# The gated delta rule in 16-token chunks, with the state carried by TensorE

## The edit

A chunk has 16 tokens, so a sequence has 128. Keys are scaled by running products of the decays. TensorE makes the products of keys with keys and queries in 32x32 tiles of the array, ScalarE copies them out of PSUM, and they go through DRAM into lanes (chunk, head). There VectorE solves the triangular system, one column after the other, while GpSimd multiplies for the second table (`delta_fold`, four units of 512 tokens). In `delta_chain` the state of eight heads is a block-diagonal 128x128 tile. For each chunk and each of two tiles TensorE reads it with keys and queries, VectorE adds what was prepared from inside the chunk, TensorE adds the outer products to the state seeded in PSUM by ScalarE, and VectorE decays and masks it into SBUF. Output rows go through DRAM token by token, and the output stage transposes them. `delta_chunks`, `delta_recurrence` and their helpers are removed.

```diff
-QUARTERS = P // (B * HEADS)
-JQ = 16 // QUARTERS
-SPAN = 64
-CHUNK = 8
-CHUNKS = SPAN // CHUNK
-PARTS = P // BH
-UNIT = 128
-UNITS = T // PARTS // UNIT
-MIX = 0
-K_OUT = MIX + CHUNK * CHUNK
-FOLDED = K_OUT + CHUNK * HD
-K_IN = FOLDED
-Q_IN = K_IN + CHUNK * HD
-DECAY = Q_IN + CHUNK * HD
-RECORD = DECAY + 1
+CHUNK = 16
+CHUNKS = T // CHUNK
+PARTS = 8
+UNIT = BLK
+UNITS = T // UNIT
+UNIT_CHUNKS = UNIT // CHUNK
+UNIT_PAIRS = UNIT_CHUNKS // 2
+LANE_CHUNKS = UNIT_CHUNKS // PARTS
+ROW_TILES = 4
...
+                def decays():
+                    alpha, beta = (ab[:, w].rearrange("p (m t) -> p m t", t=CHUNK) for w in range(2))
+                    read, write, query = (tables[:, w].rearrange("p (m t) -> p m t", t=CHUNK) for w in (K_READ, K_WRITE, Q_READ))
+                    nc.vector.memset(kept[:, :, 0], -1.0).then_inc(kept_step, 1)
+                    dve.wait_ge(ab_loaded, 2 * 16)
+                    for t in range(CHUNK):
+                        dve.wait_ge(kept_step, t + 1)
+                        nc.vector.tensor_tensor(kept[:, :, t + 1], kept[:, :, t], alpha[:, :, t], ALU.mult).then_inc(kept_step, 1)
+                    dve.wait_ge(kept_step, CHUNK + 1)
+                    nc.vector.tensor_scalar(query, kept[:, :, 1:], -1.0, None, ALU.mult).then_inc(tables_step, 1)
+                    nc.vector.tensor_copy(read, kept[:, :, 0:CHUNK]).then_inc(tables_step, 1)
+                    dve.wait_ge(tables_step, 1)
+                    nc.vector.reciprocal(write, query).then_inc(tables_step, 1)
+                    dve.wait_ge(tables_step, 3)
+                    nc.vector.tensor_tensor(write, write, beta, ALU.mult).then_inc(tables_step, 1)
+                    nc.vector.tensor_copy(ends[:], query[:, :, CHUNK - 1]).then_inc(tables_step, 1)
...
+                def store_gram(k):
+                    n, tile = STEPS[k]
+                    sp.wait_ge(gram_copied, k + 1)
+                    for g in range(4):
+                        for half in range(2):
+                            at = slice(g * 32 + half * C, g * 32 + (half + 1) * C)
+                            for w in range(2):
+                                source = products[at, k % 2].rearrange("s a r (h w t) -> s (a r h) w t", h=2, w=2)[:, :, w, half * C:(half + 1) * C]
+                                sp.dma_start(dram["delta_gram"][n, w, tile, g * 2 + half].rearrange("a h s t -> s (a h) t"), source
+                                             ).then_inc(gram_stored[k % 2], 16)
...
+                def products_of(k):
+                    n, tile = STEPS[k]
+                    pe.wait_ge(moving_ready, (k + 1) * 4)
+                    if k >= 1:
+                        pe.wait_ge(gram_copied, k)
+                    for a in range(TILES):
+                        for g in range(4):
+                            at = a * 4 + g
+                            for r in range(ROW_TILES):
+                                part = slice(32 * r, 32 * r + 32)
+                                mm = nc.tensor.matmul(gram[32 * g:32 * g + 32, r, a], k_write[part, n % 2, tile, tokens(at, 32)],
+                                                      moving[part, k % 2, at].rearrange("p h w t -> p (h w t)"), start=True, stop=True,
+                                                      tile_position=(32 * r, 32 * g))
+                    mm.then_inc(gram_ready, 1)
...
+                def mix_product(n, u):
+                    if u == C - 2:
+                        pool.wait_ge(mix_masked, n + 1)
                     else:
+                        pool.wait_ge(m_sum, n * (C - 1) + C - 2 - u)
+                    size = C - u
+                    terms = m_terms[:, 0:LANE_CHUNKS * size * size].rearrange("p (c r t) -> p c r t", c=LANE_CHUNKS, r=size)
+                    nc.gpsimd.tensor_tensor(terms, folded[:, n % 2, :, u:, C + u:].rearrange("p c t r -> p c r t"),
+                                            lanes[:, n % 2, 0, :, u, u:].unsqueeze(2).broadcast_to([P, LANE_CHUNKS, size, size]), ALU.mult
+                                            ).then_inc(m_product, 1)
...
+                def t_product(n, u):
+                    size = C - 1 - u
+                    if n or u < C - 2:
+                        dve.wait_ge(t_step, n * T_STEPS + 2 * (C - 2 - u))
+                    nc.vector.tensor_tensor(t_view(size), folded[:, n % 2, :, u + 1:, u + 1:C].rearrange("p c t r -> p c r t"),
+                                            lanes[:, n % 2, 0, :, u, u + 1:].unsqueeze(2).broadcast_to([P, LANE_CHUNKS, size, size]), ALU.mult
+                                            ).then_inc(t_step, 1)
+                def t_sum(n, u):
+                    dve.wait_ge(t_step, n * T_STEPS + 2 * (C - 2 - u) + 1)
+                    nc.vector.tensor_reduce(folded[:, n % 2, :, u, u + 1:C], t_view(C - 1 - u), AX.X, ALU.add).then_inc(t_step, 1)
+                def mix_sum(n, u):
+                    size = C - u
+                    dve.wait_ge(m_product, n * (C - 1) + C - 1 - u)
+                    nc.vector.tensor_reduce(folded[:, n % 2, :, u, C + u:],
+                                            m_terms[:, 0:LANE_CHUNKS * size * size].rearrange("p (c r t) -> p c r t", c=LANE_CHUNKS, r=size),
+                                            AX.X, ALU.add).then_inc(m_sum, 1)
+                def fold(n):
+                    begin(n)
+                    for u in range(C - 2, -1, -1):
+                        t_product(n, u)
+                        if u < C - 2:
+                            mix_sum(n, u + 1)
+                        t_sum(n, u)
+                    mix_sum(n, 0)
...
+                def load(n):
+                    slot = n % 2
+                    if n >= 2:
+                        sp.wait_ge(inner_ready, (n - 1) * UNIT_PAIRS)
+                        sp.wait_ge(sums_ready[0], (n - 1) * UNIT_CHUNKS)
+                        sp.wait_ge(sums_ready[1], (n - 1) * UNIT_CHUNKS)
+                    for tile in range(CT):
+                        sp.dma_start(folded[:, slot, tile], dram["delta_folded"][n, tile].rearrange("p a h u t -> (h u) (p a) t")
+                                     ).then_inc(loaded[slot], 16)
+                        for w, place in enumerate((ROWS_K, ROWS_V)):
+                            for head in range(HEADS // CT):
+                                at = tile * P + head * HD
+                                sp.dma_start(rows[head * C:(head + 1) * C, slot, tile, :, w],
+                                             dram["delta_rows"][place, tokens(n), at:at + HD].rearrange("(c s) i -> s c i", s=C)
+                                             ).then_inc(loaded[slot], 16)
+                        for odd in range(2):
+                            at = 32 * (2 * odd + tile)
+                            sp.dma_start(k_write[at:at + C, slot],
+                                         dram["delta_rows"][ROWS_WRITE, tokens(n), tile * P:(tile + 1) * P]
+                                         .rearrange("(m o s) d -> s m o d", o=2, s=C)[:, :, odd]).then_inc(loaded[slot], 16)
+                def store(half):
+                    for tile in range(CT):
+                        sp.wait_ge(errors_ready[tile], (half + 1) * HALF * 2)
+                    slot = half % 2
+                    for odd in range(2):
+                        for tile in range(CT):
+                            at = 32 * (2 * odd + tile) + C
+                            sp.dma_start(dram["delta_o"][half * HALF * 2 * C:(half + 1) * HALF * 2 * C, tile * P:(tile + 1) * P]
+                                         .rearrange("(m o t) d -> t m o d", o=2, t=C)[:, :, odd],
+                                         errors[at:at + C, slot * HALF:(slot + 1) * HALF]).then_inc(stored[slot], 16)
...
+                def inner_products(chunk):
+                    pair, odd = divmod(chunk, 2)
+                    n, in_unit = divmod(chunk, UNIT_CHUNKS)
+                    at = in_unit % PARTS * LANE_CHUNKS + in_unit // PARTS
+                    if not odd:
+                        pe.wait_ge(loaded[n % 2], (n // 2 + 1) * UNIT_LOADS)
+                        pe.wait_ge(expanded_ready, (pair + 1) * CT)
+                        if pair >= 1:
+                            pe.wait_ge(inner_copied, pair)
+                    for tile in range(CT):
+                        to = 32 * quadrant(chunk, tile)
+                        mm = nc.tensor.matmul(inner_sum[to:to + 32, 0:2 * P], folded[:, n % 2, tile, at], expanded[:, pair % EXPANDED, tile, odd],
+                                              start=True, stop=True, tile_position=(0, to))
+                    if odd:
+                        mm.then_inc(inner_ready, 1)
+                def turn(pair):
+                    pe.wait_ge(inner_copied, pair + 1)
+                    if pair >= 1:
+                        pe.wait_ge(reads_ready, pair * 2)
```

(143 more changed lines are left out.)

738 lines of the change are left out of this document (264 added, 474 removed).

## What the kernel has to compute

```python
def step(S, inp):
    qt, kt, vt, at, bt = inp
    v_hat = jnp.einsum('bij,bi->bj', S, kt)
    err = vt - v_hat
    S = at[:, None, None] * S + bt[:, None, None] * (kt[:, :, None] * err[:, None, :])
    o = jnp.einsum('bij,bi->bj', S, qt)
    return (S, o)
S0 = jnp.zeros((BH, DK, DV), x.dtype)
_, O = lax.scan(step, S0, (Q.swapaxes(0, 1), Kh.swapaxes(0, 1), V.swapaxes(0, 1), alpha.T, beta.T))
O = O.transpose(1, 0, 2).reshape(Bx, H, Tx, DV)
O = O * lax.rsqrt(jnp.mean(O * O, -1, keepdims=True) + EPS) * rms_w[None, :, None, :]
g = jax.nn.sigmoid(jax.nn.silu(x @ Wgd) @ Wgu).reshape(Bx, Tx, H, DV).transpose(0, 2, 1, 3)
O = (O * g).transpose(0, 2, 1, 3).reshape(Bx, Tx, H * DV)
return O @ Wo
```

## Where the time went without the edit

| | before |
|---|---|
| median of 3 runs | 1540.71 us (1539.86 to 1542.27) |
| the profiled execution's own time | 1543.77 us |
| its span (slowest core, first to last instruction) | 1542.0 us |
| cores | 1527.0 to 1542.0 us |
| VectorE / TensorE / GpSimd / ScalarE busy | 1059.3 / 978.5 / 532.3 / 631.2 us |
| DMA packets, those under 512 B | 67314, 27872 |

### Its profile

The page is one execution under the profiler, slowest core; times in us unless marked ns, Lnnn a source line. Parts: engine busy times, 40 slices in busy tenths (PEclk is TensorE's granted clock), DMA queues, the critical chain, the costliest instruction groups (busy, mean ns, idle before and its releaser), DMA issues. The chain is left out here.

```text
span 1542.0 us, 15775 instructions; the slowest of 8 cores (1527.0 to 1542.0 us)
## 1 busy us (share of the span) xinstructions
PE 978.5 (63%) x4090; PEld 504.3 (33%) x4090; DVE 1059.3 (69%) x2858; ACT 631.2 (41%) x1405; POOL 532.3 (35%) x646
## 2 busy tenths in 40 slices
PE   4799500002556655555568568889964899888845
PEld 2334200002556655555553223235211222222211
DVE  4627858977999999999945745347896555555233
ACT  3376822002333333333334356333760544455503
POOL 0003429954666666666620011225570000000002
PEclk8799855555777777777779679989985999999968
DMA  4000391077676767667601010010004433332030
GB/s 115 11 27 7 103 146 24 0 167 198 143 150 154 162 145 165 143 152 162 142 18 55 1 34 1 1 52 1 1 1 101 94 89 78 86 93 63 21 97 14
DMA packets 67314, 123.88 MB, mean 80 GB/s; under 512 B 27872, under 2 KB 49264, under 8 KB 61680
## 3 DMA queue, kind: packets, MB, share of 16 engines
q1 hardware_dynamic: 66704, 122.75, 34.9%
q0 software_dynamic: 512, 0.02, 0.0%
HBM read 82.32 MB, written 20.73 MB: 67 GB/s over the span
## 5 line engine op out<-in xcount | busy, mean ns | idle before, releaser
L2181 PE MATMUL delta_scan_sums<-delta_scan_o_terms,main_identity 128*128 128x128 f32 x1536 | 252.2, 343 | 354.2 <-POOL delta_scan_o_terms L2252 354.2
L2181 PEld LDWEIGHTS delta_scan_sums<-delta_scan_o_terms,main_identity 128*128 128x128 f32 x1536 | 246.1, 257 | 360.9 <-POOL delta_scan_o_terms L2252 360.9
L1362 DVE TENSOR_REDUCE att_heads_maxima<-att_heads_peek 128x1 f32<-128x1024 f32 x119 | 145.7, 1224 | 115.0 <-PE att_heads_peek L1271 115.0
L1346 ACT ACTIVATE att_heads_probs<-att_heads_scores 128x1024 f32<-128x1024 f32 x128 | 130.6, 1024 | 156.5 <-PE att_heads_scores L1293 156.4
L2276 DVE TENSOR_REDUCE delta_scan_banks<-delta_scan_s_terms 128x16 f32<-128x144 f32 x512 | 131.3, 300 | 22.3 <-ACT delta_scan_s_terms L2208 21.7
L1293 PE MATMUL att_heads_scores<-att_heads_q,att_heads_k 128*128 128x512 f16 (+1 forms) x512 | 134.6, 387 | 2.8 <-DVE att_heads_maxima L1362 2.8
L2272 DVE TENSOR_REDUCE delta_scan_banks<-delta_scan_terms 128x8 f32<-128x136 f32 x512 | 126.6, 291 | 0.1
L2248 POOL TENSOR_TENSOR delta_scan_o_terms<-delta_scan_state_copy,delta_first_records 128x256 f32<-128x256 f32 x128 | 88.2, 689 | 86.7 <-ACT delta_scan_state_copy L2212 82.0
L2248 POOL TENSOR_TENSOR delta_scan_o_terms<-delta_scan_state_copy,delta_kept_first 128x256 f32<-128x256 f32 x128 | 88.2, 689 | 81.4 <-ACT delta_scan_state_copy L2212 77.1
L1397 POOL DMA_DIRECT2D att_heads_q<-att_heads_shift_row x16 | 8.5, 532 | 281.9 <-DVE att_heads_shift_row L1374 281.9
L1271 PE MATMUL att_heads_peek<-att_heads_k,att_heads_q 112*128 112x512 f16 x238 | 72.8, 387 | 51.0 <-DVE att_heads_maxima L1362 25.7
(11 more groups left out here) (272 smaller groups left out, 1989.6 us busy)
## 6 DMA issues: line engine op xcount, KB each, us to landing
delta_kept_first<-delta_record SPq DMA_DIRECT2D x16, 1796.0 KB, 10.8
delta_first_records<-delta_record SPq DMA_DIRECT2D x16, 1796.0 KB, 10.7
att_heads_k<-att_hel_k SPq DMA_DIRECT2D x96, 128.0 KB, 2.4
delta_record<-delta_first_records SPq DMA_DIRECT2D x32, 224.5 KB, 9.7
ffn_experts<-in_expert SPq DMA_DIRECT2D x2, 2056.0 KB
att_o<-att_heads_out_copy SPq DMA_DIRECT2D x16, 256.0 KB, 2.4
att_heads_q<-att_hel_q SPq DMA_DIRECT2D x96, 32.0 KB, 1.9
att_heads_k<-att_dot_k SPq DMA_DIRECT2D x48, 64.0 KB, 2.3
```

Of the source, the lines that this page charges most:

```text
L1346: nc.scalar.activation(probs[:, t % PROBS], scores[:, t % 2], ACT.Exp, scale=LOGIT_SCALE).then_inc(probs_ready, 1)
L1362: nc.vector.tensor_reduce(maxima[:, tile, part:part + 1], flat(peek_place(g)), AX.X, ALU.max).then_inc(peek_read, 1)
L2181: mm = nc.tensor.matmul(sums[:, 0:COLUMNS], c["identity"][:], o_terms[:, slot, e].rearrange("p m j t -> p (m j t)"), start=e == 0, stop=e ...
```

## Expected

VectorE's serial recurrence and the tables ahead of it were taken as the bound, 569 us on the path. Solve 165, first load 50, chain 295 and output and gate tables 10 make 520, 49 less: 1492 us, range 1395 to 1595.

## On the chip

The kernel now needs 5.9% more time.

The kernel became slower: 1636.28 us, the median of 4 runs (1627.20 to 1647.23), against 1541.49 us (4 runs). The ratio is 1.0592 (95% interval 1.0509 to 1.0676). In two of the four runs some cores of one die show a clock of 0.72 instead of 0.73 or more and end some 20 us later, which makes the interval wide.

The account below looks back on a forecast made before the run.

Parts of the forecast that it names:

- 165 us for the solve: Stage making a chunk's tables: four units on VectorE, held up by small DRAM packets, 165 us in all.
- 50 for the first load of the chain: Before the recurrence: 25,600 packets of its first rows cost 50 us before a step can run.
- 295 for the chain: Recurrence: 128 steps across TensorE and VectorE at 2.3 us each, about 295 us.
- 10 for other things: Output and gate tables, outside solve and recurrence, add about 10 us.
- way to a slower end: Recurrence and solve: small matmuls and hand-overs keep a step at 2.8 us, small packets hold the solve at 200; 1590 us.
- the price of TensorE's work: Recurrence step: about 1,090 columns for reads, writes, inner products and half a transpose, 1.4 us.
- handing over: Recurrence step: some 0.9 us of passing to VectorE's operations of about 300 ns cannot be hidden.
- The reading: TensorE's rate in the recurrence, from the old scan's 128-column matmul: 252.2 us over 1536, 164 ns back to back.
- The products of the solve: VectorE in the solve: some 17,000 elements a unit, priced at 1.2 ns each.
- The fill before the first solve: Start of the solve stage, before VectorE's first unit: 20 us.
- The solves' four runs of VectorE: VectorE's solve work with 45 starts and the scaling: about 30 us a unit, 120 us for four.
- Packets of 64 bytes: DMA in the solve: 19,500 small packets a unit at 1.9 ns each need 37 us and may overtake VectorE.

## Afterwards

### Why the prediction was wrong

The forecast was 1492 us (1395 to 1595); measured were 1636 us. Its sum was 165 us for the solve (the stage that makes the tables of a chunk), 50 for the first load of the chain, 295 for the chain (the recurrence, 128 steps) and 10 for other things, 520 us in place of 569. The three stages took 249, 36 and 378.

**The main cause: the chain ran at half of TensorE's clock.** The recurrence, which VectorE had carried, was put on TensorE, and all eight cores ran it at a granted clock of 0.50. In a run of the same chain with a burst of 190 unused matmuls that led straight into it, six cores kept 1.00 through it: 2.01 us a step, and these cores were done by 1518.7 to 1528.2 us, though their chains began 16 to 26 us later than without the burst. Two cores fell back to 0.50: 2.93 us a step, done at 1636.9 and 1644.3 us. So the clock is worth 0.93 us a step, or 118 us in 127 steps. By this estimate, 1627.75 - 118, the kernel would stand near 1510 us, faster than the 1541 before. The forecast had no term for the clock, and its way to a slower end did not name it.

**The step of the forecast that failed** is the price of TensorE's work: 1.4 us a step, which with 0.9 us of handing over gave 2.3 us and a chain of 295 us. It was 2.94 us and 378 us. Three things are in it:
- The reading. 164 ns was taken for one matmul of 128 columns, from 252.2 us over 1,536 records of the old scan. But a float32 matmul leaves two records there: the old kernel has 32 rounds of 24 matmuls, 768 for the 1,536, and a burst of 110 unused ones left 220. So a matmul had taken 328 ns, at a mean clock of 0.74, and 1,090 columns at this rate are 2.8 us a step before any overlap, not 1.4.
- The clock. In the chain TensorE was busy 336 of 378 us, 2.6 us a step, at 0.50, and 87.1 of 100 us, 1.75 us a step, at 1.00. Of the 1.2 us by which its part was too small, about 0.35 stand at the full clock too, and 0.85 came with the half clock.
- The handing over. TensorE stood idle 0.3 us a step at either level, not 0.9. This miss went the other way. That 2.3 us lies near the 2.01 of the full clock is therefore no merit of the sum: two errors partly cancel in it (0.35 too little, 0.6 too much).

The Trainium skill, page "TensorE: Matmul & The Clock Gate", section "Part 1: The HAM clock gate", states that the slow clock is the default and that activity releases it. The trace agrees in part: the unused burst went to 1.00, and the pause after it to 0.50. The chain with two unused matmuls more a chunk, shown busy 95 of 95 us, stayed at 0.50.

**A cause within the chain, the order of TensorE's queue, is real but small.** The inner products of a later chunk do stand between the errors and the writes. Narrowing them to an eighth took the step from 2.94 to 2.44 us. Placing half of their columns behind the writes, at the full work and with the solve's queue order mended, took it to 2.79 only, with TensorE busy 99 of 100 us and the kernel at 1565 us. At 0.50 TensorE is nearly full, so a changed order can give little. Placing one tile's before and the other's behind the writes made it worse, 3.39 us at 0.50: one tile's took 1.06 us by itself, while both side by side took 1.32.

**The solve: 165 us forecast, 249 measured, as large a miss as the chain's.** Four parts:
- An order of queues that was not seen in the diff. ScalarE's copy of the next unit's keys, which needs VectorE's scaling after the solve, stood before the copy-out of products that were ready. VectorE waited 21.2 and 21.9 us. With the order of TensorE's and ScalarE's queues changed and nothing else, these waits went and the kernel took 1583.8 us, 44 less, still 42 above before.
- The products of the solve were sized at 1.2 ns an element; 19,840 elements took 75.9 us, 3.8 ns each, 52 us more. Read in memory order they took 66.1 us, so the step of 32 elements between reads is 10 us of it. The rest goes with GpSimd's products beside them: in memory order VectorE ended 0.28 us after GpSimd with 256 elements, 0.42 with 400 and 0.95 with 900, about 1.1 ns an element, as if it had begun only then. No run took GpSimd's products away, so this share is read from rows and not shown by itself. The Trainium skill, page "SBUF — State Buffer", section "SBUF: two separate sides", states that a VectorE operation with two inputs in SBUF and a GpSimd operation that reads SBUF exclude each other for a whole instruction. The rows agree: 2.58 us of GpSimd and 3.24 us of VectorE, started 0.83 us later, end 1.49 us apart.
- The fill before the first solve was 42 us (206 to 248.4) for the 20 forecast. The solves' four runs of VectorE, the scaling included, came to 156 us for 120, although their products alone took 52 us more than sized: the rest of their work had been sized too high.
- The end of the stage, the store of the last unit and its landing, took 8 us. Fill, solves, the two waits and the end make 42 + 156 + 43 + 8 = 249.

**Packets of 64 bytes did not bind in the solve.** They were taken at 1.9 ns each, 37 us a unit. With 65,000 of them still stored, the waits before the second and third solve went when only the queue order changed. The first load of the chain was 36 us for the 50 forecast; SyncE was issuing its 38 transfers for 26 of them (455.3 to 481.6), and what more it waited for was not tested. What was held right: the load costs before the chain, later loads hide, and the output's transposes cost nothing (46 us for 46).

**The strongest way to a slower end** was named as a step of 2.8 us and a solve of 200 us, 1590 us. Both came, and more: 2.94 and 249. The reason named for the step, small matmuls and hand-overs, was not the one measured, the clock.

Open is what decides whether the chain holds the clock of 1.00. Behind the burst two cores lost it within 10 us of the chain's start and six didn't, at the same code. With the inner products split by tile and no burst, four of eight cores rose from 0.50 to 1.00 within the chain, at four different times, and four didn't.

### What to carry to other kernels

When work moves to TensorE, price it at both of its clocks (here 2.01 and 2.94 us a step) and ask which one it will be granted; before you divide a busy time by a count, see how many records one matmul leaves (here two). In this case a chain of small dependent matmuls ran at half clock from end to end, though it was busy nine tenths of the time. Read each engine's queue for an instruction that waits for a later stage and stands in front of one that is ready. A busy share near 1 at the low clock (here 99 of 100 us) means that reordering gains little; what is left is less work or the higher clock, and the second was not under control here.

### What the runs showed of the hardware that was not expected

- The same chain ran at either level for nearly its whole length: after one burst six cores ran it at 1.00, and two fell to 0.50 within 10 us of its start and stayed there. With the inner products split by tile and no burst, core 1 stayed at 0.50 to the end of the chain while core 4 rose to 1.00 near 510 us, 18 us after its start.
- A busy share by the profile did not tell the clock: 95 of 95 us busy at 0.50 in the chain with unused matmuls, 87 of 100 us busy at 1.00 in the chain behind the burst.
- Matmuls in different column groups of the array overlapped: at 0.50 one tile's inner products took 1.06 us by themselves and both tiles' side by side 1.32 us. Apart, with the writes between them, the step was 0.45 us longer, at the same columns.
- A float32 matmul of 128 columns left two records: 110 matmuls, 220 records. At 1.00 these came at 92 in 10 us, 217 ns a matmul.
- A burst of 110 matmuls took the clock to 1.00 for more than 20 us. TensorE then stood idle for 7.5 us before the chain, and the chain ran at 0.50.
